# Cross-attention and FP4 FFN on eight cores: x by halves, biases as matrix rows, V placed by DMA, bounds on VectorE, idle products in front

## What was changed

- x is laid out in DRAM so that each of its two halves is one contiguous block of a partition's rows.
- b_k and b_q are loaded as rows and turned by TensorE. b_v and b_o are loaded into rows 0, 32 and 64 of one tile, split into three bf16 parts, and added by one bf16 product with ones ahead of the f32 products of V and of the output. GpSimd's four bias additions go.
- V is placed into its chunks by DMAs from SBUF to SBUF (`place_v`) in place of products with a shifted identity and five ScalarE copies.
- The bound is one VectorE operation instead of two of ScalarE. Its operands are viewed as odd rows (65 columns as 5 rows of 13, 33 as 3 of 11).
- All products with the scale are GpSimd's.
- 72 products that nobody reads (`keep`) stand between TensorE's first real ones.
- The order of calls of every engine, and that of the loads, is new.

```diff
-def block_bounds(nc, act, u, n, floor):
-    nth_bound = u.nth("bound", n)
-    act.wait_ge(u.amax_done, u.nth("maxima", n))
-    nc.scalar.activation(u.rec[n], u.amax[n], ACT.Relu, bias=floor[:, 0:1], scale=SIXTH_UP).then_inc(u.div_done, 1)
-    act.wait_ge(u.div_done, 2 * nth_bound - 1)
-    nc.scalar.activation(u.rec[n], u.rec[n], ACT.Identity, bias=floor[:, 1:2], scale=1.0).then_inc(u.div_done, 1)
+def block_inverses(nc, dve, u, n):
+    nth_inverse, columns = u.nth("inverse", n), u.amax[n].shape[1] + 1
+    rows = ODD_ROWS[columns]
+    between = u.bounds[:, 0:rows, 0:columns // rows]
+    dve.wait_ge(u.amax_done, u.nth("maxima", n))
+    need(dve, u.rec_done, nth_inverse - 1)
+    nc.vector.tensor_scalar(between, u.amax_odd[n], SIXTH_UP, FLOOR, ALU.mult, ALU.max).then_inc(u.div_done, 1)
+    dve.wait_ge(u.div_done, nth_inverse)
+    nc.vector.reciprocal(u.rec_odd[n].rearrange("p (r c) -> p r c", r=rows), between).then_inc(u.rec_done, 1)
...
-SCALED_BY_DVE = {("w", 2), ("w", 5), ("w", 8), ("w", 11), ("w", 14), ("h", 1), ("h", 3)}
...
+            def load_bias():
+                sp.wait_ge(bias_zero, 1)
+                sp.dma_start(bias[0:BIAS_ROWS:32, 0:D], b_v.partition_broadcast(3)).then_inc(ld_bv, 16)
+                sp.dma_start(bias[0:BIAS_ROWS:32, D:2 * D], b_o.partition_broadcast(3)).then_inc(ld_bo, 16)
+
+            def place_v(n):
+                sp.wait_ge(v_copied, 1)
+                sp.wait_ge(chunk_zero, len(CHUNKS))
+                by_half = vaug.rearrange("p (n h) d -> p n h d", n=2)
+                at, w = CHUNKS[n]
+                for s, h in enumerate(CHUNK_HEADS[n]):
+                    first, end = max(at, h * CTX), min(at + w, (h + 1) * CTX)
+                    sp.dma_start(v_chunk[n][first - at:end - at, :, s, :],
+                                 by_half[first - h * CTX:end - h * CTX, :, h, :]).then_inc(v_placed, 16)
...
-            def add_bias(e):
-                pool.wait_ge(ld_bo, 16)
-                pool.wait_ge(xn_ready, nth("x_layernorm", e))
-                nc.gpsimd.tensor_tensor(x_res[:, e, :], x_res[:, e, :], bo[:, :], ALU.add).then_inc(xb_ready, 1)
...
+            def keep(n):
+                pe.wait_ge(ident_ready, IDENT_STEPS)
+                for _ in range(KEEP):      # KEEP = 8, nine calls
+                    nc.tensor.matmul(sc[:, 2, 512 - P:], ident[:, :], ident[:, :], start=True, stop=True)
...
+                nc.tensor.matmul(bank_of(("o", e))[:, :], ones[:, :], bias_parts[:, D:2 * D], start=True, stop=False)
                 for c in range(KC):
                     last = nc.tensor.matmul(bank_of(("o", e))[:, :], aT[:, e % 2, c, :], wo[:, c, :],
-                                            start=(c == 0), stop=(c == KC - 1))
+                                            start=False, stop=(c == KC - 1))
```

More of the change, by code:

```diff
@@ new lines @@
+    "exps": ((0, 0), (0, 2), (0, 1), (1, 1), (1, 2), (1, 0), (2, 2), (2, 0), (3, 2), (2, 1), (3, 1), (3, 0)),
+    "h_factors": (0, 2, 4, 3, 1, 5),
+    "h_high": (0, 4, 2, 3, 1, 5),
+    "h_inverse": (0, 4, 2, 3, 1, 5),
+    "h_low": (0, 4, 2, 3, 1, 5),
+    "h_maxima": (0, 4, 2, 3, 1, 5),
+    "h_over_scale": (0, 4, 2, 3, 1, 5),
+    "h_round": (0, 4, 2, 3, 1, 5),
+    "h_rounded": (0, 4, 2, 3, 1, 5),
+    "h_squares": (0, 4, 2, 3, 1, 5),
+    "h_times_scale": (0, 4, 2, 3, 1, 5),
+    "normalize": ((0, 0), (0, 1), (1, 1), (1, 0), (2, 0), (2, 1), (3, 1), (3, 0)),
@@ L201, with __init__ @@
 HALF_ORDER = [
[4 rows of a table removed]
[4 rows of a table added]
 ]
 HALVES = {name: (slot, sum(s == slot for _, s in HALF_ORDER[0:i])) for i, (name, slot) in enumerate(HALF_ORDER)}
+ODD_ROWS = {65: 5, 33: 3}
 class Units:
-    def __init__(self, kind, values, amax, rec, gain, sems):
+    def __init__(self, kind, values, amax, rec, amax_odd, rec_odd, bounds, gain, sems):
         self.kind, self.values, self.amax, self.rec, self.gain = kind, values, amax, rec, gain
+        self.amax_odd, self.rec_odd, self.bounds = amax_odd, rec_odd, bounds
         self.amax_done, self.div_done, self.rec_done, self.normed = sems[0:4]
@@ L331, in program @@
         v_chunk = [sb(f"v_chunk{n}", [P, 2, len(heads), DH + 1]) for n, heads in enumerate(CHUNK_HEADS)]
-        bk, bq = sb("bk", [P, GROUPS]), sb("bq", [P, GROUPS])
-        bo = sb("bo", [P, D])
+        b_rows, bk = sb("b_rows", [2 * GROUPS, P]), sb("bk", [P, GROUPS])
+        bias = sb("bias", [BIAS_ROWS, 2 * D])
+        bias_parts, ones = sb("bias_parts", [BIAS_ROWS, 2 * D], BF16), sb("ones", [BIAS_ROWS, P], BF16)
         floor = sb("floor", [P, 3])
@@ L356, in program @@
         k_ps, v_ps = sc[:, 0, 0:GROUPS * CTX], sc[0:CTX, 1, :]
[L357 to L362, removed]
         def units(kind, values, gain):
             counts = [v.shape[1] // BLK for v in values]
-            amax, rec = [sb(f"{kind}_{n}", [P, sum(counts)]) for n in ("amax", "rec")]
+            amax, rec = [sb(f"{kind}_{n}", [P, len(values), max(counts) + 1]) for n in ("amax", "rec")]
+            bounds = sb(f"{kind}_bounds", [P, ODD_ROWS[max(counts) + 1], (max(counts) + 1) // ODD_ROWS[max(counts) + 1] + 1])
             sems = [sem(f"{kind}_{n}") for n in
@@ L370, in units @@
                                                   "scaled_dve", "factored")]
-            amaxes, recs = [[t[:, sum(counts[0:n]):sum(counts[0:n + 1])] for n in range(len(values))]
-                            for t in (amax, rec)]
-            return Units(kind, values, amaxes, recs, gain, sems), amax
+            (amaxes, recs), (amaxes_odd, recs_odd) = [[[t[:, n, 0:count + spare] for n, count in enumerate(counts)]
+                                                       for t in (amax, rec)] for spare in (0, 1)]
+            return Units(kind, values, amaxes, recs, amaxes_odd, recs_odd, bounds, gain, sems), amax
         def flat(ap):
@@ L383, in program @@
                                  for u in range(UNITS)], None)
-        y_units, _ = units("y", [x_n[:, e, :] for e in range(TILES)], y_gain)
-        h_units, _ = units("h", [flat(w_raw[:, chunk_units(n)[0]:chunk_units(n)[-1] + 1, :]) for n in range(NCH)],
+        y_units, y_amax = units("y", [x_n[:, e, :] for e in range(TILES)], y_gain)
+        h_units, h_amax = units("h", [flat(w_raw[:, chunk_units(n)[0]:chunk_units(n)[-1] + 1, :]) for n in range(NCH)],
                            (h_scales6[:, 0:1], h_scales6[:, 1:2]))
@@ L559, in out_rows @@
                 sp.dma_start(by_partition(out)[:, t, :], x_res[:, t, :]).then_inc(st_out, 16)
+            load_u(1)
+            load_bias()
             load_u(0)
+            load_ctx()
             load_x(1)
-            load_u(1)
-            load_ctx()
+            load_u(2)
+            load_u(3)
             load_x(0)
             load_wk()
-            load_u(2)
-            load_u(3)
-            load_bo()
+            load_wv()
+            load_u(7)
             load_wq()
-            load_bv()
+            load_u(5)
             load_u(4)
+            load_u(8)
             load_u(9)
-            load_wv()
-            load_u(8)
+            place_v(0)
+            load_wo()
+            place_v(4)
             load_u(10)
-            load_u(5)
+            place_v(2)
             load_u(6)
-            load_u(7)
             w_turn(0)
-            load_wo()
             w_turn(1)
+            place_v(3)
+            place_v(1)
+            w_turn(2)
             w_turn(3)
-            w_turn(2)
+            w_turn(5)
             w_turn(8)
+            load_u(16)
+            w_turn(10)
             w_turn(4)
             load_u(13)
-            w_turn(5)
             y_turn(0)
-            load_u(16)
-            w_turn(10)
             load_u(14)
@@ L630, in identity, with ones_rows, amax_zeros @@
                 nc.gpsimd.memset(mhalf[:, :], -0.5).then_inc(ident_ready, 1)
+            def ones_rows():
+                nc.gpsimd.memset(bias[:, :], 0.0).then_inc(bias_zero, 1)
+                nc.gpsimd.memset(ones[:, :], 0.0).then_inc(ones_ready, 1)
+                for n, row in enumerate(range(0, BIAS_ROWS, 32)):
+                    pool.wait_ge(ones_ready, n + 1)
+                    nc.gpsimd.memset(ones[row:row + 1, :], 1.0).then_inc(ones_ready, 1)
+                pool.wait_ge(ones_ready, 4)
+            def amax_zeros():
+                for t in (w_amax, y_amax, h_amax):
+                    nc.gpsimd.memset(t[:, :, :], 0.0).then_inc(amax_zero, 1)
             def constants():
@@ L709, in _ @@
+            w_over_scale(10)
+            w_times_scale(5)
+            w_times_scale(4)
             w_over_scale(9)
-            w_over_scale(10)
-            w_times_scale(4)
+            w_low(5)
+            w_times_scale(8)
+            w_times_scale(10)
+            y_root(0)
             w_low(8)
+            w_low(10)
             w_times_scale(7)
             w_low(4)
+            y_over_scale(0)
             w_low(7)
-            y_root(0)
-            w_over_scale(6)
-            w_times_scale(10)
@@ L745, in _ @@
```

(339 more changed lines are left out.)

668 lines of the change are left out of this document (232 added, 436 removed), and 46 rows, old and new, of tables (FILL_ORDER, HALF_ORDER, SILU_ORDER, SQUARE_ORDER).

## The computation

```python
x = x + xattn(layernorm(x), ctx, ctx)   # 16 heads of 32, 77 context rows, b_q, b_k, b_v, b_o
x = x + ffn(layernorm(x))

def fp4_quant_dequant(x):               # blocks of 16 along the last dimension
    scale = max(max|xb| / 6, 1e-12)
    return GRID[searchsorted(MID, |xb / scale|)] * sign(xb) * scale

def fp4_linear(x, w):
    return einsum('bsk,nk->bsn', fp4_quant_dequant(x), fp4_quant_dequant(w))

ffn(x) = fp4_linear(silu(fp4_linear(x, w_gate)) * fp4_linear(x, w_up), w_down)   # 512 -> 1408 -> 512
```

## The kernel as it stood

| what | value |
| --- | --- |
| median time of the timed runs | 209.58 us (209.5 to 209.65, 2 runs) |
| time of the profiled execution | 192.86 us |
| its span, slowest core (5) | 190.8 us |
| spans of the cores | 185.5 to 190.8 us |
| mean granted TensorE clock of the cores | 0.935 to 0.962 |
| TensorE (PE) busy | 168.1 us, 88% |
| GpSimd (POOL) busy | 141.6 us, 74% |
| VectorE (DVE) busy | 146.6 us, 77% |
| ScalarE (ACT) busy | 119.7 us, 63% |
| GpSimd's low halves (L481, units) | 23 of 2048 ns |
| f32 products 128x128 by 128x128 (L826) | 281 ns |

### Profiler output for the unedited kernel

The page is one execution under the profiler, slowest core; times in us unless marked ns, Lnnn a source line. Parts: engine busy times, 40 slices in busy tenths (PEclk is TensorE's granted clock), DMA queues, the critical chain, the costliest instruction groups (busy, mean ns, idle before and its releaser), DMA issues. The chain is left out here.

```text
span 190.8 us, 2811 instructions; the slowest of 8 cores (185.5 to 190.8 us)
## 1 busy us (share of the span) xinstructions
PE 168.1 (88%) x873; PEld 103.6 (54%) x873; DVE 146.6 (77%) x230; ACT 119.7 (63%) x280; POOL 141.6 (74%) x98
## 2 busy tenths in 40 slices
PE   6516999999789999898976999999999899999890
PEld 6516999499558575673442444445445453444340
DVE  0488989999997999899996889949989898540031
ACT  0454635596999999996695665776776875630000
POOL 6055635999999998879895495999999999934000
PEclk9955569999999999999997999999999999999999
DMA  5799999428965096234989396034772399257405
GB/s 158 238 299 328 339 398 304 149 50 127 237 142 110 20 151 162 44 69 80 143 189 196 98 274 124 5 66 87 146 141 56 66 206 172 52 110 63 105 12 210
DMA packets 54582, 28.28 MB, mean 148 GB/s; under 512 B 50779, under 2 KB 50907, under 8 KB 54056
## 3 DMA queue, kind: packets, MB, share of 16 engines
q1 hardware_dynamic: 54280, 28.11, 65.0%
q10 hardware_dynamic: 288, 0.00, 0.1%
HBM read 14.48 MB, written 1.05 MB: 81 GB/s over the span
## 5 line engine op out<-in xcount | busy, mean ns | idle before, releaser
L906 PE MATMUL tp<-gu,xT 128*128 128x512 f16 (+1 forms) x288 | 59.9, 368 | 3.5 <-DMA gu<-half 2.7
L481 POOL TENSOR_TENSOR half<-w_raw,half 128x1024 f16<-128x1024 f32 (+1 forms) x23 | 47.0, 2048 | 5.4 <-ACT half L477 5.3
L906 PEld LDWEIGHTS tp<-gu,xT 128*128 128x128 f16 x288 | 28.0, 99 | 34.9 <-issue 5.3
L266 POOL TENSOR_TENSOR w_raw<-w_raw,w_rec 128x1024 f32<-128x1024 f32 (+1 forms) x17 | 32.0, 1882 | 11.3 <-DVE w_rec L261 11.3
L277 DVE SCALAR_TENSOR_TENSOR w_raw<-sq,w_raw 128x1024 f32<-128x1024 f32 (+1 forms) x23 | 26.9, 1169 | 5.9 <-ACT sq L272 5.9
L477 ACT ACTIVATE half<-w_raw 128x1024 f16<-128x1024 f32 (+1 forms) x23 | 23.8, 1037 | 11.0 <-POOL w_raw L289 5.5
L272 ACT ACTIVATE sq<-w_raw 128x1024 f32<-128x1024 f32 (+1 forms) x23 | 23.3, 1013 | 7.6 <-POOL w_raw L266 2.7
L236 DVE TENSOR_REDUCE w_amax<-w_raw 128x64 f32<-128x1024 f32 (+1 forms) x17 | 20.0, 1181 | 8.3 <-DMA w_raw<-in_ffn_w 8.2
L289 POOL TENSOR_TENSOR w_raw<-w_raw,w_amax 128x1024 f32<-128x1024 f32 (+1 forms) x12 | 22.3, 1859 | 3.3 <-ACT w_amax L1159 2.4
L921 PE MATMUL sc<-dnT,gu 128*128 128x512 f16 x99 | 22.5, 379 | 1.2 <-DMA gu<-half 1.2
L283 DVE SCALAR_TENSOR_TENSOR w_raw<-sq,w_raw 128x1024 f32<-128x1024 f32 (+1 forms) x16 | 18.4, 1152 | 0.2
(11 more groups left out here) (109 smaller groups left out, 268.0 us busy)
## 6 DMA issues: line engine op xcount, KB each, us to landing
w_raw<-in_ffn_w SPq DMA_DIRECT2D x16, 512.0 KB, 12.9
x_res<-in_x SPq DMA_DIRECT2D x2, 512.0 KB, 8.5
dnT<-in_wkT SPq DMA_DIRECT2D x1, 1024.0 KB, 12.6
gu<-in_wqT SPq DMA_DIRECT2D x1, 1024.0 KB, 15.6
dnT<-in_wvT SPq DMA_DIRECT2D x1, 1024.0 KB, 19.4
wo<-in_woT SPq DMA_DIRECT2D x1, 1024.0 KB, 9.1
out<-x_res SPq DMA_DIRECT2D x4, 256.0 KB, 2.3
gu<-half SPq DMA_TRANSPOSE x17, 4.6
```

Source lines behind the costliest of these rows:

```text
L266: nc.gpsimd.tensor_tensor(blocks(u.values[n]), blocks(u.values[n]), per_block(u.rec[n]), ALU.mult) \
L481: engine.tensor_tensor(halves_of(kind, n, 1), whole_of(kind, n), halves_of(kind, n, 0), ALU.subtract) \
L906: last = nc.tensor.matmul(bank_of(name)[:, 0:width], yT[:, a, c, t * P:(t + 1) * P], gu[:, units_[0]:units_[-1] + 1, :, w, c * P:(c + 1) * P],
```

## Forecast, written ahead of the run

Behind 114 us GpSimd and TensorE were taken to bind the kernel together. Plus 7 in the tail, minus 4 for inverses, minus 3 in front, minus 2 for ScalarE's queue gave minus 2 us: 207.5 us, range 200 to 215.

## Measured

The edit cost 2.7% of the run time.

The changed kernel is slower: 1.0274 times the kernel before, interval 1.020 to 1.035. It takes 198.7 to 201.49 us where the kernel before takes 193.17 to 195.84 us, so about 5.3 us more. The 209.58 us given ahead of the prediction come from runs in which the cores of one die had a lower clock; the ratio leaves such runs of either kernel out.

What follows compares the result with a forecast made beforehand.

Steps and rivals of the forecast that it cites:

- Front: TensorE's products in 10 to 20 us and as many behind at twice the clock, less idle products: 3 us net won.
- a way to 216 us: GpSimd's 7 us reach the end in full, front's gain is eaten: 216 us; slower by over 2% had chance 0.22.
- GpSimd's tail: Behind 114 us, four of seven products with the scale, 7.2 us, fall into GpSimd's full stretch: plus 7 us.
- Earlier inverses: Without ScalarE's two bound operations between VectorE's maxima and inverses, 4 of GpSimd's 11.3 us of waiting are won.
- ScalarE's shorter queue: ScalarE's queue loses 54 bound operations and the five copies of V: 2 us won.
- VectorE level: VectorE's work stays level: new bounds and bias subtractions take about what the products with the scale took.

## Looking back

### Why the prediction was wrong

The prediction said 207.5 us where the kernel before stood at 209.58, a gain of 1%; the kernel came out 2.7% slower than before, a loss of 5.3 us.

**Main cause.** The changed order of the front holds up TensorE's first real results, and with them VectorE and GpSimd. Two more weight units are loaded ahead of the key weights, the turned maximum stands ahead of the key product, and 72 idle products stand ahead of both. So the key product (TensorE's product for the attention's keys) starts at 25.5 us instead of 16.7, VectorE works 15.45 of the 20 us from 20 to 40 instead of 19.24 and GpSimd 10.07 instead of 13.98, and the first output product comes 4.2 us later. VectorE is busy for 38 of the next 40 us, so it can't catch up. With the loads, the products and VectorE's maxima put back toward the old order and 32 idle products instead of 72, the changed kernel took 194.42 us where the kernel before took 192.19 on the same chip, 1.012 times instead of 1.027, VectorE worked 19.04 of the 20 us, and the first output product started at 64.5 us instead of 68.3 (64.1 before). That is some 3 of the 5.3 us, from one execution of each. The run changed load order, product order and number of idle products together, so their shares are not told apart.

**Second part.** One of VectorE's four 128x1 operations with two tensor inputs (minus the mean times the inverse deviation, for the second layernorm) took 3.3 to 3.5 us on all eight cores of that kernel, 0.09 to 0.15 us in the kernel before. With one tensor input in its place, and three loads put ahead of V's placements, the time fell on to 192.65 to 193.74 us and the last output product ended at 92.9 us instead of 95.4. In the changed kernel as it was, it took that long on only two of eight cores, and the edit to that operation alone gave no gain (199.65 us, one run). The prediction did not have this term.

**Front, forecast as 3 us won.** This step failed, in its sign. It priced the front by TensorE: 5.00 us of products in 10 to 20 us at a granted clock of 0.52 would run at 1.00. They did, and the key product fell from 7.08 to 3.69 us. But what came out of TensorE was wanted by VectorE, and came later: 8.8 us for the key product. The prediction named a way to 216 us in which the idle products and V's placements eat this gain; the idle products and the order around them took more than the gain. The idle products put alone into the kernel before made it 1.032 times as long, 6 us. Taken out of the changed kernel they gave nothing (1.029 against 1.027), since TensorE then waited for x and a maximum, and ran at 0.65 clock in 20 to 40 us. The Trainium skill, in "TensorE: Matmul & The Clock Gate", section "What's actually happening", says the throttled clock is the default and activity lifts it; the trace agrees (1.00 with idle products, 0.65 without), but here the clock wasn't what the end hung on.

**GpSimd's tail, forecast as 7 us lost.** The direction was right, the size not: the down products, which the tail feeds, take 32.1 us instead of 29.4, so 2.7 us. That the seven moved products make these 2.7 us is likely, not shown: moved alone in the kernel before, they lengthened the down products to 32.6 us, but given back to VectorE in the changed kernel they shortened them only to 31.3. As a whole the seven moved alone, without a new order, cost 17.7 us. ScalarE stood 24.0 us before high halves of GpSimd's products instead of 5.5 (and 3.9 for VectorE's): where an engine waits in order, the price of a moved operation is also what stands behind that wait. Giving the seven back in the changed kernel made it 1.052 times the kernel before instead of 1.027, so nothing shows this term as the main cause.

**Earlier inverses, forecast as 4 us won.** Wrong. GpSimd waited 11.3 us for inverses before and 11.9 after, though ScalarE's two operations, the first of 344 ns, no longer stood between. What is left between is VectorE's in-order queue, so that the wait comes from there is likely. The bounds put alone on VectorE made the kernel before 1.042 times as long, and GpSimd waited 12.4 us.

**ScalarE's shorter queue, forecast as 2 us won.** ScalarE did lose 12.7 us of work, 6.4 of them from 40 to 80 us, where it had been as full as VectorE (37.89 of 40 us, 31.46 after). But VectorE stayed full there (37.93 and 38.42), and no gain is to be seen: the first output product came 4.2 us later.

**VectorE level.** Its new bounds (5.6 us) and bias subtractions (3.3 us) do take about what the products took (8.6 us), as the prediction said. Still it went from 146.6 to 151.8 us, since its four operations for the mean took 5.2 us on the slowest core instead of 0.5. And the bias subtractions (2.08 and 1.21 us) stand in the front, where it is short of time.

### What to carry to other kernels

Price a change of the front at the engine that is full afterwards, not at the one that idles at a low clock: ask when each of its inputs arrives in the new order. Idle products for the clock stand in TensorE's queue like real ones; put in only as many as fit before the next real input is there, and none ahead of a result that another engine waits for. Read how full an engine is by stretch: ScalarE, busy for 63% of the whole span, was as full as VectorE from 40 to 80 us. Here each move of work onto VectorE or GpSimd alone lost time (1.042 and 1.092 times). Where queues are in order, a moved operation can hold up a third engine for longer than its own length: ScalarE stood up to 5.0 us at a time for products of 1.9 us.

### What was not expected of the hardware

A VectorE operation on 128x1 elements with two tensor inputs in SBUF took 3.44 us beside GpSimd, where 0.09 to 0.15 us is its length in the kernel before. It ended at 92.40 us, as the last of three GpSimd operations without a gap (1.08, 1.95 and 1.17 us) ended at 92.39. With one tensor input and a scalar it took 0.18 us on average. The Trainium skill states this in "SBUF — State Buffer", section "SBUF: two separate sides": VectorE with two SBUF inputs and a GpSimd operation that reads SBUF exclude each other for a whole instruction, and so do GpSimd and VectorE in one of its two-port modes. The trace agrees for the two inputs, and shows that it can be longer than one instruction: VectorE was not let in between three of GpSimd's.

One tensor input is no safeguard by itself. In the kernel before, this VectorE operation with one tensor input stands beside a product of GpSimd and ends with it, at 29.11 and 29.09 us, on the slowest core; on every core its first call takes 1.81 us, the others 0.15 to 0.17:

```profile
27.30 1.81 DVE L1438 TENSOR_SCALAR wmax_all<-wmax_all 128x2 int32<-128x2 int32 x1
```

```profile
27.16 1.93 POOL L266 TENSOR_TENSOR w_raw<-w_raw,w_rec 128x1024 f32<-128x1024 f32 x1 [3.09 <-DVE w_rec L261]
```

Which form it ran in, the trace doesn't show.
